# Linear attention on one core: the residual's mean and variance on ACT with summing passes, and a new split of the heads

## The chip, the core and the metric

The kernel runs on one core of a Trainium2 chip. The core has TensorE (PE: matrix products, which read the on-chip memory SBUF and write the banks of PSUM), VectorE (DVE), ScalarE (ACT: one function per instruction, applied to `scale * x + bias`) and GpSimd (POOL), and SyncE for transfers. Each engine works through its own list of instructions in order and waits on semaphores for what other engines deliver. The metric is the device time of one execution in microseconds; lower is better.

## The reference

A sequence of four sublayers over 8 sequences of 1024 tokens with 128 features in fp32, each followed by "add the residual and normalise". The change is in the third, causal linear attention with 16 heads of 8 features. Cut to what matters:

```python
def _layernorm(x, axis=-1, eps=1e-05):
    m = jnp.mean(x, axis=axis, keepdims=True)
    v = jnp.var(x, axis=axis, keepdims=True)
    return (x - m) / jnp.sqrt(v + eps)

def _L1_attn_ref(x, Wq, bq, Wk, bk, Wv, bv, Wo, bo):
    q = (x @ Wq.T + bq).reshape(B, S, H, hd).transpose(0, 2, 1, 3)   # k and v alike
    q = _phi(q); k = _phi(k)                                         # phi = elu + 1
    kv_cum = jnp.cumsum(k[..., :, None] * v[..., None, :], axis=2)
    k_cum = jnp.cumsum(k, axis=2)
    num = jnp.einsum('bhsd,bhsde->bhse', q, kv_cum)
    den = jnp.einsum('bhsd,bhsd->bhs', q, k_cum)
    out = num / (den[..., None] + EPS)
    out = out.transpose(0, 2, 1, 3).reshape(B, S, D)
    return out @ Wo.T + bo

x = _layernorm(x + _L0_attn_ref(x, ...), axis=-1)      # softmax attention in windows
x = _layernorm(x + _L0_ffn_ref(x, ...), axis=-1)
x = _layernorm(x + _L1_attn_ref(x, ...), axis=-1)      # the stage that is changed
x = _layernorm(x + _L1_ffn_ref(x, ...), axis=-1)       # gated feed-forward, 512 hidden
```

## The kernel before, in words

The 8192 tokens are 64 tiles of 128 tokens, 8 tiles to a sequence. `X` holds all of them in SBUF through the four stages. The order of the work is written out by hand, engine by engine, in functions of the same name: `batch3` is one sequence of the linear attention on each engine, the first and last sequence unrolled, the six between them a rolled loop. Each engine works on several tiles at once: in step t it does its part for tile t and, according to how far a part stands from the end of the pipeline, for tiles t-2 to t+4.

What happens to one tile t in the linear attention, with the lines of the kernel before:

1. ACT copies the tile (`stage_x3`, `xg`), PE transposes it, ACT reads it back (`read_x3`, `xT`), and PE projects it to q, k and v (`project3`, bank QKV).
2. ACT `features`: v is copied to `va` (L866) and `ex` = exp(qk - 1) is formed (L867). VectorE `elu` makes `phi` from `ex` and the bank (L1181).
3. GpSimd `products`: `kv`, for each of 16 heads the 8 x 9 products of k with v and a one, 1152 elements per token (L1556).
4. The running sum over tokens is a product with a triangular matrix on PE, in three parts of heads given by `SPLIT`. Part 0 is summed exactly, in fp32 from `kv` itself (L511). Parts 1 and 2 are summed from two rounded halves: ACT `round_kv` rounds them to `kvh` (L874), VectorE `low_kv` forms the rest `kvl` of part 1 (L1188), GpSimd `low_kv` that of part 2 (L1564), and PE adds both (L514). `upto` sums up to a token within the tile, `behind` adds the rest of the tile for the next tiles.
5. VectorE `attend` multiplies the sums with q (`prod`, L1198, three instructions), `finish` reduces them to numerators and denominators (L1207), ACT adds the epsilon (`denominators`, L889), and VectorE takes the reciprocal (L1213) and forms the quotient `o` (L1220).
6. PE transposes `o`, ACT reads it (`read_o3`), and PE projects it and adds the residual tile (`out_project3`, bank Y3).
7. The normalisation: ACT copies the sum to `z` (`read_z3`, L883). One step later VectorE takes mean and variance with bn_stats (L1210) and bn_aggr (L1216, behind a drain), within `finish`. GpSimd `scale3` turns them into scale and shift with four operations on one number per token (L1539 to L1542), and ACT `norm3` writes the tile back to `X` (L892).

In step t, ACT's order is: kvh of tile t+1, va and ex of t+2, oT of t-1, xT of t+3, norm of t-2, xg of t+4, z of t-1, denominators of t. VectorE's is: the products of t, phi of t+2, kvl of t+1, then `finish` of t with the statistics of t-1. GpSimd's is: kvl of t+1, kv of t+2, scale of t-1.

Behind the last tile stands the start of the feed-forward stage, whose first steps are interleaved with the end of this one: `gate_tanh`, `round_gated` (`hah`) on ACT, `gate` on VectorE, `low_gated` (`hal`, L1594) on GpSimd.

Of the kernel before, what the change touches and what calls it, by code (L numbers as in the profile page):

```python
# [35 lines left out]
ALU = mybir.AluOpType  # L36
ACT = mybir.ActivationFunctionType
# [16 lines left out]
EPS = 1e-5  # L54
EPS_LINEAR = 1e-6
QUAD = 32
SPLIT = [(0, 6), (6, 11), (11, 16)]


W4_UP, W4_H1 = 0, 2 * HIDDEN  # L60
# [90 lines left out]
def tile_of(X, t):  # L151

    return X[:, bass.ds(t, 1), :].rearrange("p a n -> p (a n)")


def build(nc, a, out):
    with ExitStack() as ctx:
# [108 lines left out]
        def st(name, shape, dt=F32):  # L266
            return own_stage.enter_context(nc.sbuf_tensor(name, shape, dt))
# [3 lines left out]
        for n, at, rows in (("w1T", W4_UP, P), ("w2T", W4_UP + HIDDEN, P), ("h1T", W4_H1, HIDDEN), ("h2T", W4_H2, HIDDEN)):  # L271
# [57 lines left out]
        den3 = st("den3", [P, HEADS])  # L329
        o3 = st("o3", [P, P])  # L330
        oT3 = st("oT3", [P, P])
        z3 = [st(f"z3{i}", [P, P]) for i in range(2)]
        rsg = [st(f"rsg{i}", [P, GT]) for i in range(2)]
        shiftg = [st(f"shiftg{i}", [P, GT]) for i in range(2)]
        mv3 = [st(f"mv3{i}", [P, 2]) for i in range(2)]
        st3 = st("st3", [P, 6])
        rs3 = [st(f"rs3{i}", [P, 1]) for i in range(2)]
        shift3 = [st(f"shift3{i}", [P, 1]) for i in range(2)]
        (l_xg, l_tr, l_xT, l_qkv, l_qread, l_phi, l_kv, l_kvh, l_kvl, l_kvl2, l_cum, l_ones, l_num, l_den, l_rec,
         l_read, l_yread, l_o, l_oT, l_oTs, l_y, l_z, l_stats, l_scale, x3_ready) = map(sem, (  # L340
            "l_xg", "l_tr", "l_xT", "l_qkv", "l_qread", "l_phi", "l_kv", "l_kvh", "l_kvl", "l_kvl2", "l_cum", "l_ones", "l_num", "l_den", "l_rec",
            "l_read", "l_yread", "l_o", "l_oT", "l_oTs", "l_y", "l_z", "l_stats", "l_scale", "x3_ready"))
# [421 lines left out]
        def _(act):  # L764
# [95 lines left out]
            def features(t, k):  # L860

                act.wait_ge(l_qkv, t + 1)
                wait(act, l_phi, t - 1)
                wait(act, l_kv, t - 1)
                qk = QKV[:, 0:2 * P].rearrange("p (c n) -> p c n", c=2)
                act.activation(va3[k % 2][:, :, 0:HD], QKV[:, 2 * P:3 * P].rearrange("p (h d) -> p h d", d=HD), ACT.Copy)  # L866
                act.activation(ex3[k % 2][:], qk, ACT.Exp, bias=minus[:, 0:1]).then_inc(l_qread, 1)  # L867

            def round_kv(t, k):
                act.wait_ge(l_kv, t + 1)  # L870

# [6 lines left out]
                wait(act, l_y, t)  # L878
                act.activation(oT3[:], OT[:, 0:P], ACT.Copy).then_inc(l_oTs, 1)

            def read_z3(t, i):
                act.wait_ge(l_y, t + 1)
                act.activation(z3[i][:], Y3[:, 0:P], ACT.Copy).then_inc(l_yread, 1)  # L883

            def denominators(t):

# [4 lines left out]
            def norm3(t, i):  # L891
                act.activation(tile_of(X, t), z3[i][:], ACT.Identity, bias=shift3[i][:, 0:1], scale=rs3[i][:, 0:1]).then_inc(x3_ready, 1)  # L892

            def norm_ffn(h, t):

# [7 lines left out]
            def batch3(n):  # L903
                for k in range(PER_BATCH):
                    t = PER_BATCH * n + k
                    if there(t + 1):
                        round_kv(t + 1, k + 1)
                    if there(t + 2):
                        features(t + 2, k + 2)
                    if there(t - 1):  # L910
                        read_o3(t - 1)
                    wait(act, l_scale, t - 1)
                    if there(t + 3):
                        read_x3(t + 3)
                    if there(t - 2):
                        norm3(t - 2, k % 2)
                    if there(t + 4):
                        stage_x3(t + 4, k)
                    if there(t - 1):
                        read_z3(t - 1, (k - 1) % 2)  # L920
                    denominators(t)
                    if isinstance(n, int) and n == 0 and k >= PER_BATCH // 2:
                        for j in range(2):
                            norm_ffn((k - GT) // 2, (2 * k + j) % GT)
                    if isinstance(n, int) and t == TILES - 4:
                        act.wait_ge(x3_ready, 2 * GT)
# [116 lines left out]
                batch3(n)  # L1043
            batch3(BATCH - 1)
            gate_tanh(0, 0)
            read_o3(TILES - 1)
            gate_tanh(0, 1)
            act.wait_ge(l_read, 3 * TILES)
            round_gated(0, 0)
            read_z3(TILES - 1, 1)  # L1050
            gate_tanh(0, 2)
            round_gated(0, 1)
            gate_tanh(0, 3)
            round_gated(0, 2)
            round_gated(0, 3)
            act.wait_ge(l_scale, TILES - 1)
            norm3(TILES - 2, 0)
            read_x4(1)
            stage_x(2, g_tr, g_xg)
            act.wait_ge(l_scale, TILES)  # L1060
            norm3(TILES - 1, 1)
            steps(0)
            with act.Fori(1, GROUPS - 3) as g:
                steps(g)
# [8 lines left out]
        def _(dve):  # L1073
# [124 lines left out]
                dve.tensor_tensor(prod[:, lo:hi], SUMS[part][:, 0:n * NE * HD].rearrange("p (h e d) -> p h e d", e=NE, d=HD),  # L1198
                                  q.unsqueeze(2).to_broadcast([P, n, NE, HD]), ALU.mult).then_inc(l_read, 1)

            def finish(t, k):


                quotient, residual, i = there(t), there(t - 1), (k - 1) % 2
                if quotient:
                    dve.wait_ge(l_read, 3 * t + 3)
                    dve.tensor_reduce(num, prod[:], AX.X, ALU.add).then_inc(l_num, 1)  # L1207
                if residual:
                    dve.wait_ge(l_yread, t)
# [7 lines left out]
                if quotient:
                    dve.wait_ge(l_rec, t + 1)
                    wait(dve, l_oT, t)
                    dve.tensor_tensor(o3[:].rearrange("p (h d) -> p h d", d=HD), num[:, :, 0:HD],  # L1220
                                      rec3[:].unsqueeze(2).to_broadcast([P, HEADS, HD]), ALU.mult).then_inc(l_o, 1)

            def batch3(n):
                for k in range(PER_BATCH):
                    t = PER_BATCH * n + k
                    attend(t, k, 0)
                    attend(t, k, 1)
                    attend(t, k, 2)
                    if there(t + 2):
                        elu(t + 2, k + 2)  # L1230
                    if there(t + 1):
                        low_kv(t + 1, k + 1)
                    if isinstance(n, int) and t == TILES - 1:
# [188 lines left out]
        def _(pool):  # L1422
# [225 lines left out]
```

## Time and profile before

| | |
|---|---|
| time, median of 3 runs | 1428.22 us (1425.16 to 1428.46) |
| the profiled execution's own time | 1428.14 us |
| its span in the profile | 1426.3 us |
| busy: PE, VectorE, ACT, GpSimd | 95%, 80%, 75%, 64% |
| granted TensorE clock, mean | 0.989 of full speed |
| the linear attention, VectorE's first to last reduction | 760.7 to 1063.2 us |

From the page, the busy tenths of 40 slices of 35.7 us each (9 is 90% or more); VectorE's row stands further down:

```profile
PE   6999999999999999998898999999998999999997
...
ACT  5999999999999999996564656565656777777774
POOL 2666666666666666665888999999973444344343
```

The first 18 slices are the softmax attention, the next three the short second stage, then come some nine slices of linear attention, and the last ten are the gated feed-forward. A timeline row gives the start in us, the duration in us, the engine, the line, the operation, what it writes and reads, how many instructions were merged, and in brackets how long the engine stood idle before and what ended that. Names carry no buffer numbers, so tiles of different steps read alike. Instructions of one engine overlap by some hundredths, so what one costs is better read from start to start than from its duration.

### The profile page before, as it was taken

The page shows a single profiled execution, that of the slowest core. Times are in us where ns is not written, and L with a number is a line of the kernel's source. Part 1 is how long each engine was busy: PE and PEld are TensorE (multiplying, and loading weights), DVE is VectorE, ACT ScalarE, POOL GpSimd, SP SyncE. Part 2 cuts the span into 40 slices and gives each one's busy share as a digit, 9 for nine tenths or more (in the row PEclk, how much of TensorE's full clock was granted, in tenths as well). Part 3 has the DMA queues.
Part 4 walks back from the last instruction along what each step waited for, and adds up shares of the span by engine and source line. Part 5 has one row for each costly group of instructions (what it writes and reads, how often), then busy time and mean ns, then how long its engine had stood idle before and what let it go on. Part 6 is the DMA issues. An engine that isn't in the chain of part 4 may idle for free.

```text
span 1426.3 us, 43240 instructions
## 1 busy us (share of the span) xinstructions
PE 1353.8 (95%) x13530; PEld 976.7 (68%) x13530; DVE 1143.8 (80%) x2843; ACT 1075.3 (75%) x2419; POOL 911.8 (64%) x1420
## 2 busy tenths in 40 slices
PE   6999999999999999998898999999998999999997
PEld 4677777776777767775565666666666888888885
DVE  6888888888888888886897999999994667667665
ACT  5999999999999999996564656565656777777774
POOL 2666666666666666665888999999973444344343
PEclk8999999999999999999999999999999999999999
DMA  3200000000000000000000000000000000000000
GB/s 99 69 15 14 12 15 11 15 11 15 11 15 13 13 15 11 15 11 2 0 1 2 1 1 0 0 0 0 0 1 1 8 15 12 10 15 12 10 15 23
DMA packets 32840, 18.04 MB, mean 13 GB/s; under 512 B 3616, under 2 KB 31392, under 8 KB 32800
## 3 DMA queue, kind: packets, MB, share of 16 engines
q1 hardware_dynamic: 31520, 16.94, 4.1%
q10 hardware_dynamic: 1280, 0.59, 0.1%
q8 instruction: 22, 0.36, 0.1%
q14 instruction: 18, 0.15, 0.0%
HBM read 13.33 MB, written 4.19 MB: 12 GB/s over the span
## 4 chain that ended last, share of the span: by engine, by line
PE 69%; DVE 18%; issue 4%; POOL 4%; ACT 2%; POOLq 2%; DVEq 1%; DMA 0%; ACTq 0%
PE bank L669 23%; PE bank L437 9%; PE bank L467 9%; DVE bank L1207 5%; PE bank L424 5%; DVE prod L1198 4%; PE bank L474 3%; PE bank L446 3%; PE bank L455 3%; DVE kvl L1188 3%; PE bank L410 2%; PE bank L412 2%; PE bank L411 2%; PE bank L487 2%; DVE phi L1181 1%
## 5 line engine op out<-in xcount | busy, mean ns | idle before, releaser
L1123 DVE TENSOR_REDUCE m<-bank 128x4 f32<-128x512 f32 x512 | 329.1, 684 | 62.7 <-PE bank L424 61.2
L805 ACT ACTIVATE probs<-bank 128x1024 f32<-128x1024 f32 x256 | 248.3, 1023 | 24.4 <-PE bank L455 24.4
L1461 POOL TENSOR_TENSOR kx<-kT,cst 128x512 fp32r<-128x512 f32 x128 | 133.0, 1039 | 126.6 <-ACT kT L781 114.0
L1594 POOL TENSOR_TENSOR hal<-gated,hah 128x512 fp32r<-128x512 f32 x64 | 82.1, 1295 | 177.9 <-ACT hah L1003 177.7
L787 ACT ACTIVATE qx<-bank,bqs,cst 128x128 f32<-128x128 f32 x512 | 191.9, 462 | 0.0
L424 PE MATMUL bank<-kx,qr 32*128 32x512 f32 x512 | 167.8, 637 | 5.0 <-DVE m L1123 1.3
L1556 POOL TENSOR_TENSOR kv<-va,phi 128x1152 f32<-128x1152 f32 x64 | 156.5, 2446 | 5.1 <-DVE phi L1181 4.8
L1012 ACT ACTIVATE hid<-bank,scol 128x512 f32<-128x512 f32 x128 | 88.4, 690 | 88.4 <-PE bank L669 88.2
L437 PE MATMUL bank<-qx,kT 32*128 32x512 f32 x1024 | 147.9, 643 | 0.0
L467 PE MATMUL bank<-probs,vz 128*32 128x128 f32 x4096 | 138.4, 276 | 5.9 <-DVE on L1138 1.9
L467 PEld LDWEIGHTS bank<-probs,vz 128*32 128x32 f32 x4096 | 104.3, 109 | 40.3 <-issue 21.7
L446 PE MATMUL bank<-mxT,pick_r 32*128 32x256 f32 x1024 | 129.8, 369 | 0.0
L511 PE MATMUL bank<-kv,cst 128*128 128x432 f32 x240 | 114.0, 557 | 10.9 <-DVE prod L1198 5.3
L1428 POOL TENSOR_TENSOR rs<-rs,half 128x1 f32<-128x1 f32 (+1 forms) x158 | 104.1, 659 | 12.5 <-POOL rs L1427 0.2
L446 PEld LDWEIGHTS bank<-mxT,pick_r 32*128 32x128 f32 x1024 | 74.3, 184 | 51.4 <-issue 42.6
L1364 DVE TENSOR_TENSOR hcl<-hid,hch 128x512 fp32r<-128x512 f32 x64 | 44.7, 698 | 79.3 <-ACT hch L1013 79.3
L669 PE MATMUL bank<-hah,w4h 128*128 128x512 f32 x256 | 103.5, 404 | 3.4 <-POOL hal L1594 3.4
L669 PE MATMUL bank<-hbh,w4h 128*128 128x512 f32 x256 | 103.1, 403 | 0.7 <-DVE hbl L1364 0.7
L669 PE MATMUL bank<-hal,w4h 128*128 128x512 f32 x256 | 101.7, 397 | 0.0
L669 PE MATMUL bank<-hbl,w4h 128*128 128x512 f32 x256 | 100.4, 392 | 0.0
L1198 DVE TENSOR_TENSOR prod<-bank,phi 128x360 f32<-128x360 f32 (+1 forms) x192 | 94.8, 548 | 2.6 <-issue 1.7
L1364 DVE TENSOR_TENSOR hbl<-hid,hbh 128x512 fp32r<-128x512 f32 x64 | 61.9, 967 | 35.2 <-ACT hbh L1013 34.6
(205 smaller groups left out, 3751.1 us busy)
## 6 DMA issues: line engine op xcount, KB each, us to landing
xTw<-in_xT SPq DMA_DIRECT2D x64, 64.0 KB, 1.8
X<-in_x SPq DMA_DIRECT2D x64, 64.0 KB, 1.8
out_y<-X SPq DMA_DIRECT2D x15, 256.0 KB, 2.3
w<-in_h1T SPq DMA_DIRECT2D x1, 1024.0 KB, 6.7
w<-in_h2T SPq DMA_DIRECT2D x1, 1024.0 KB, 10.2
cst<-in_cst SPq DMA_DIRECT2D x1, 392.0 KB, 3.5
w<-in_w3T SPq DMA_DIRECT2D x1, 256.0 KB, 2.9
w<-in_w1T SPq DMA_DIRECT2D x1, 256.0 KB, 3.1
```

Source lines behind the costliest of these rows:

```text
L424: pe.matmul(M[:, g % 2 * 512:(g % 2 + 1) * 512], qr[r][rows, :], kx[r][rows].rearrange("p j k -> p (j k)"), start=True, stop=True).then_in ...
L437: pe.matmul(S[:, g * 512:(g + 1) * 512], kT[r][rows, :], qx[r][rows].rearrange("p j q -> p (j q)"), start=True, stop=False)
L446: pe.matmul(S[:, g * 512 + a * 2 * P:g * 512 + (a + 1) * 2 * P], pick_r[rows, a, :], mxT[b][rows].rearrange("p e q -> p (e q)"), start=Fal ...
L467: mm = pe.matmul(O[g * QUAD:(g + 1) * QUAD, a * P:(a + 1) * P], vz[r][:, g, a, e * QUAD:(e + 1) * QUAD], probs[b][:, g, j, :], start=e == ...
L511: return pe.matmul(SUMS[0][:, 0:(hi - lo) * NE * HD], exact, kv[k % 4][:, lo:hi].rearrange("p h e d -> p (h e d)"), start=start, stop=True ...
L669: mm = pe.matmul(bank, w[i], x[j], start=c == 0 and n == 0, stop=c == len(pairs) - 1 and n == len(parts) - 1)
L787: last = act.activation(qx[r][:, j, :], PJ[:, 0:P], ACT.Identity, bias=bqs[b][:, j:j + 1], scale=cst[:, C_MQ + j:C_MQ + j + 1])
L805: act.activation(probs[b][:, 2 * half:2 * half + 2].rearrange("p g j q -> p (g j q)"), S[:, half * 1024:(half + 1) * 1024], ACT.Exp).then_ ...
L1123: dve.tensor_reduce(m32[b][:, g, 0:J], M[:, g % 2 * 512:(g % 2 + 1) * 512].rearrange("p (j k) -> p j k", k=P), AX.X, ALU.max, negate=True) ...
L1198: dve.tensor_tensor(prod[:, lo:hi], SUMS[part][:, 0:n * NE * HD].rearrange("p (h e d) -> p h e d", e=NE, d=HD), q.unsqueeze(2).to_broadcas ...
L1461: pool.tensor_tensor(kx[r][:], kT[r][:].unsqueeze(1).to_broadcast([P, J, P]), cst[:, C_MK:C_MK + J].unsqueeze(2).to_broadcast([P, J, P]), ...
L1556: pool.tensor_tensor(kv[k % 4][:], va3[k % 2][:].unsqueeze(3).to_broadcast([P, HEADS, NE, HD]), phi[k % 4][:, 1, :].rearrange("p (h d) -> ...
```

## The change

Four things, of which the diff follows.

- `SPLIT` becomes 4, 6 and 6 heads: part 0, summed exactly, loses two heads; the parts that are summed from high and low halves have twelve heads together instead of ten. kvh grows from 720 to 864 elements per token, both kvl from 360 to 432, the exact sums shrink from 432 to 288 columns.
- VectorE's bn_stats, drain and bn_aggr are gone. ACT's copy of z also gives the sum of each token over its features (`accum_out`), `negative_mean` makes the mean's negative from it, `squares` forms (z - mean)^2 with its sum, and `variance` divides and adds the epsilon.
- GpSimd's `scale3` keeps two operations of four: the power and the product with the negative mean.
- All this reaches over one step more: scale is for tile t-2, norm for tile t-3, and z has four buffers. At the stage's end the last two tiles' parts are written out between the feed-forward's first steps; GpSimd does tile 62's scale ahead of the first four hal products, and tile 63's behind them.

```diff
-SPLIT = [(0, 6), (6, 11), (11, 16)]
+SPLIT = [(0, 4), (4, 10), (10, 16)]
...
-            def read_z3(t, i):
+            def read_z3(t, i, z):
                 act.wait_ge(l_y, t + 1)
-                act.activation(z3[i][:], Y3[:, 0:P], ACT.Copy).then_inc(l_yread, 1)
+                act.activation(z3[z][:], Y3[:, 0:P], ACT.Copy, accum_out=sum3[i][:]).then_inc(l_yread, 1)
+
+            def negative_mean(t, i):
+                act.wait_ge(l_yread, t + 1)
+                act.activation(less3[i][:], sum3[i][:], ACT.Copy, scale=-1.0 / P).then_inc(l_less, 1)
+
+            def squares(t, i, z):
+                act.wait_ge(l_less, t + 1)
+                act.activation(sq3[:], z3[z][:], ACT.Square, bias=less3[i][:, 0:1], accum_out=squares3[i][:]).then_inc(l_squares, 1)
+
+            def variance(t, i):
+                act.wait_ge(l_squares, t + 1)
+                act.activation(var3[i][:], squares3[i][:], ACT.Identity, bias=eps[:, 0:1], scale=1.0 / P).then_inc(l_stats, 1)
...
                     if there(t + 1):
                         round_kv(t + 1, k + 1)
+                    if there(t - 2):
+                        squares(t - 2, k % 2, (k - 2) % 4)
                     if there(t + 2):
                         features(t + 2, k + 2)
+                    if there(t - 2):
+                        variance(t - 2, k % 2)
                     if there(t - 1):
                         read_o3(t - 1)
-                    wait(act, l_scale, t - 1)
+                    wait(act, l_scale, t - 2)
                     if there(t + 3):
                         read_x3(t + 3)
-                    if there(t - 2):
-                        norm3(t - 2, k % 2)
+                    if there(t - 3):
+                        norm3(t - 3, (k - 1) % 2, (k - 3) % 4)
...
                     denominators(t)
+                    if there(t - 1):
+                        negative_mean(t - 1, (k - 1) % 2)
...
             gate_tanh(0, 0)
+            squares(TILES - 2, 0, 2)
             read_o3(TILES - 1)
             gate_tanh(0, 1)
             act.wait_ge(l_read, 3 * TILES)
             round_gated(0, 0)
-            read_z3(TILES - 1, 1)
+            act.wait_ge(l_scale, TILES - 2)
+            norm3(TILES - 3, 1, 1)
+            read_z3(TILES - 1, 1, 3)
+            variance(TILES - 2, 0)
...
-            def finish(t, k):
-                quotient, residual, i = there(t), there(t - 1), (k - 1) % 2
...
-                if residual:
-                    dve.wait_ge(l_yread, t)
-                    dve.bn_stats(st3[:], z3[i][:])
...
-                if residual:
-                    dve.drain()
-                    dve.bn_aggr(mv3[i][:], st3[:]).then_inc(l_stats, 1)
...
-                pool.tensor_tensor(shift3[i][:], mv3[i][:, 0:1], minus[:], ALU.mult)
-                link(pool.tensor_tensor(rs3[i][:], mv3[i][:, 1:2], eps[:, 0:1], ALU.add))
-                link(pool.tensor_tensor(rs3[i][:], rs3[i][:], half[:, 0:1], ALU.pow))
-                pool.tensor_tensor(shift3[i][:], shift3[i][:], rs3[i][:], ALU.mult).then_inc(l_scale, 1)
+                link(pool.tensor_tensor(rs3[i][:], var3[i][:], half[:, 0:1], ALU.pow))
+                pool.tensor_tensor(shift3[i][:], less3[i][:], rs3[i][:], ALU.mult).then_inc(l_scale, 1)
...
-                    if there(t - 1):
-                        scale3(t - 1, (k - 1) % 2)
+                    if there(t - 2):
+                        scale3(t - 2, k % 2)
...
-            scale3(TILES - 1, 1)
...
+            scale3(TILES - 2, 0)
             low_gated(0)
+            scale3(TILES - 1, 1)
```

How the lists of instructions look in the rolled loop. ACT, one step of the kernel before (the ISA and REGISTER rows are steps of the sequencer):

```order
L874 ACTIVATE kvh<-kv 128x720
L866 ACTIVATE va<-bank 128x16x8
L867 ACTIVATE ex<-bank,minus 128x256
L879 ACTIVATE oT<-bank 128x128
L856 REGISTER_ALU
L858 ACTIVATE xT<-bank 128x128
L892 ISA
L892 ACTIVATE X<-z,shift,rs 128x128
L853 ISA
L853 ACTIVATE xg<-X 128x128
L883 ACTIVATE z<-bank 128x128
L889 ACTIVATE den<-bank,eps_linear 128x16
```

The same step of ACT after the change:

```order
L877 ACTIVATE kvh<-kv 128x864
L894 ACTIVATE sq,squares<-z,less 128x128
L869 ACTIVATE va<-bank 128x16x8
L870 ACTIVATE ex<-bank,minus 128x256
L898 ACTIVATE var<-squares,eps 128x1
L882 ACTIVATE oT<-bank 128x128
...
L886 ACTIVATE z,sum<-bank 128x128
L904 ACTIVATE den<-bank,eps_linear 128x16
L890 ACTIVATE less<-sum 128x1
```

Three instructions more: squares stands between kvh and va, var behind ex, less behind the denominators. The rows of xT, X and xg between oT and z are as before.

VectorE, from phi to the first product of the next tile, before:

```order
L1181 SCALAR_TENSOR_TENSOR phi<-ex,bank 128x256
L1188 TENSOR_TENSOR kvl<-kv,kvh 128x360
L1207 TENSOR_REDUCE bank<-prod 128x144
L1210 BN_STATS st<-z 128x6
L1213 RECIPROCAL rec<-den 128x16
L1216 BN_AGGR mv<-st 128x2
L1220 TENSOR_TENSOR o<-bank,rec 128x128
```

and after:

```order
L1209 SCALAR_TENSOR_TENSOR phi<-ex,bank 128x256
L1216 TENSOR_TENSOR kvl<-kv,kvh 128x432
L1231 TENSOR_REDUCE bank<-prod 128x144
L1233 RECIPROCAL rec<-den 128x16
L1236 TENSOR_TENSOR o<-bank,rec 128x128
```

Nothing stands between reduction, reciprocal and quotient any more, and kvl is a fifth longer.

## Rows read from the trace of the kernel before

**Rows 1.** The page's busy tenths, 40 equal slices of the span.

```profile
DVE  6888888888888888886897999999994667667665
```

**Rows 2.** The list of line L1207: count, ns min/median/max, first and last start.

```profile
L1207 DVE TENSOR_REDUCE bank<-prod x64: 1345/1348/1355, 760.7 to 1063.2; 128x144 f32<-128x1152 f32 x64
```

**Rows 3.** Timeline of VectorE, one tile: start us, us, engine, line, operation.

```profile
901.30 1.35 DVE L1207 TENSOR_REDUCE bank<-prod 128x144 f32<-128x1152 f32 x1
902.56 0.28 DVE L1210 BATCH_NORM_STATS2 st<-z 128x6 f32<-128x128 f32 x1
902.99 0.25 DVE L1213 RECIPROCAL rec<-den 128x16 f32<-128x16 f32 x1
903.33 0.18 DVE L1216 BATCH_NORM_AGGREGATE mv<-st 128x2 f32<-128x6 f32 x1
903.43 0.29 DVE L1220 TENSOR_TENSOR o<-bank,rec 128x128 f32<-128x128 f32 x1
...
905.04 0.41 DVE L1181 SCALAR_TENSOR_TENSOR phi<-ex,bank 128x256 f32<-128x256 f32 x1
905.37 0.74 DVE L1188 TENSOR_TENSOR kvl<-kv,kvh 128x360 fp32r<-128x360 f32 x1
906.03 1.35 DVE L1207 TENSOR_REDUCE bank<-prod 128x144 f32<-128x1152 f32 x1
```

**Rows 4.** Timeline of GpSimd, the same tile.

```profile
900.95 2.47 POOL L1556 TENSOR_TENSOR kv<-va,phi 128x1152 f32<-128x1152 f32 x1
903.60 0.19 POOL L1539 TENSOR_TENSOR shift<-mv,minus 128x1 f32<-128x1 f32 x1 [0.18 <-DVE mv L1216]
...
904.76 0.95 POOL L1564 TENSOR_TENSOR kvl<-kv,kvh 128x360 fp32r<-128x360 f32 x1
905.67 2.47 POOL L1556 TENSOR_TENSOR kv<-va,phi 128x1152 f32<-128x1152 f32 x1
```

**Rows 5.** Timeline of ACT, the same tile.

```profile
902.68 0.27 ACT L889 ACTIVATE den<-bank,eps_linear 128x16 f32<-128x16 f32 x1 [0.60 <-DVE bank L1207]
903.54 0.80 ACT L874 ACTIVATE kvh<-kv 128x720 fp32r<-128x720 f32 x1 [0.58 <-POOL kv L1556]
904.25 0.26 ACT L866 ACTIVATE va<-bank 128x128 f32<-128x128 f32 x1
904.40 0.47 ACT L867 ACTIVATE ex<-bank,minus 128x256 f32<-128x256 f32 x1
```

**Rows 6.** Timeline of VectorE, the stage's first tiles.

```profile
762.40 0.25 DVE L1213 RECIPROCAL rec<-den 128x16 f32<-128x16 f32 x1 [0.34 <-ACT den L889]
762.69 0.29 DVE L1220 TENSOR_TENSOR o<-bank,rec 128x128 f32<-128x128 f32 x1
...
764.67 0.42 DVE L1181 SCALAR_TENSOR_TENSOR phi<-ex,bank 128x256 f32<-128x256 f32 x1 [0.30 <-ACT ex L867]
765.01 0.53 DVE L1188 TENSOR_TENSOR kvl<-kv,kvh 128x360 fp32r<-128x360 f32 x1
```

**Rows 7.** Timeline of GpSimd, the stage's first tiles.

```profile
765.17 2.40 POOL L1556 TENSOR_TENSOR kv<-va,phi 128x1152 f32<-128x1152 f32 x1 [0.48 <-DVE phi L1181]
```

**Rows 8.** The list of line L1556, columns as in rows 2.

```profile
L1556 POOL TENSOR_TENSOR kv<-va,phi x64: 2173/2471/2484, 749.9 to 1053.8; 128x1152 f32<-128x1152 f32 x64
```

**Rows 9.** Groups by line and shape: count | busy us, mean ns | idle before.

```profile
L511 PE MATMUL bank<-kv,cst 128*128 128x432 f32 x240 | 114.0, 557 | 10.9 <-DVE prod L1198 5.3 <-issue 3.3
...
L781 ACT ACTIVATE kT<-bank,bq 128x128 f32<-128x128 f32 x128 | 47.0, 367 | 10.3 <-PE bank L412 6.2 <-DVE mxT L1129 3.8
...
L514 PE MATMUL bank<-kvl,upper_r 128*128 128x360 f32 x128 | 42.2, 330 | 0.0
...
L940 ACT ACTIVATE xs<-xs 128x1 f32<-128x1 f32 x8 | 1.6, 203 | 9.2 <-PE bank L567 9.2
```

**Rows 10.** Timeline of VectorE at an end of the rolled loop.

```profile
913.46 1.05 DVE L1198 TENSOR_TENSOR prod<-bank,phi 128x432 f32<-128x432 f32 x2 [0.27 <-issue]
```

**Rows 11.** Timeline of GpSimd at the stage's end.

```profile
1069.38 0.19 POOL L1539 TENSOR_TENSOR shift<-mv,minus 128x1 f32<-128x1 f32 x1 [2.66 <-DVE mv L1216]
```

More of the change, by code:

```diff
@@ L331, in build @@
         oT3 = st("oT3", [P, P])
-        z3 = [st(f"z3{i}", [P, P]) for i in range(2)]
+        z3 = [st(f"z3{i}", [P, P]) for i in range(4)]
         rsg = [st(f"rsg{i}", [P, GT]) for i in range(2)]
         shiftg = [st(f"shiftg{i}", [P, GT]) for i in range(2)]
-        mv3 = [st(f"mv3{i}", [P, 2]) for i in range(2)]
-        st3 = st("st3", [P, 6])
+        sq3 = st("sq3", [P, P])
+        sum3 = [st(f"sum3{i}", [P, 1]) for i in range(2)]
+        less3 = [st(f"less3{i}", [P, 1]) for i in range(2)]
+        squares3 = [st(f"squares3{i}", [P, 1]) for i in range(2)]
+        var3 = [st(f"var3{i}", [P, 1]) for i in range(2)]
         rs3 = [st(f"rs3{i}", [P, 1]) for i in range(2)]
@@ L339, in build @@
         (l_xg, l_tr, l_xT, l_qkv, l_qread, l_phi, l_kv, l_kvh, l_kvl, l_kvl2, l_cum, l_ones, l_num, l_den, l_rec,
-         l_read, l_yread, l_o, l_oT, l_oTs, l_y, l_z, l_stats, l_scale, x3_ready) = map(sem, (
+         l_read, l_yread, l_o, l_oT, l_oTs, l_y, l_z, l_less, l_squares, l_stats, l_scale, x3_ready) = map(sem, (
             "l_xg", "l_tr", "l_xT", "l_qkv", "l_qread", "l_phi", "l_kv", "l_kvh", "l_kvl", "l_kvl2", "l_cum", "l_ones", "l_num", "l_den", "l_rec",
-            "l_read", "l_yread", "l_o", "l_oT", "l_oTs", "l_y", "l_z", "l_stats", "l_scale", "x3_ready"))
+            "l_read", "l_yread", "l_o", "l_oT", "l_oTs", "l_y", "l_z", "l_less", "l_squares", "l_stats", "l_scale", "x3_ready"))
         own_stage.close()
@@ L889, in denominators, with norm3 @@
                 act.activation(den3[:].unsqueeze(2), num[:, :, HD:NE], ACT.Identity, bias=eps_linear[:, 0:1]).then_inc(l_den, 1)
-            def norm3(t, i):
-                act.activation(tile_of(X, t), z3[i][:], ACT.Identity, bias=shift3[i][:, 0:1], scale=rs3[i][:, 0:1]).then_inc(x3_ready, 1)
+            def norm3(t, i, z):
+                act.activation(tile_of(X, t), z3[z][:], ACT.Identity, bias=shift3[i][:, 0:1], scale=rs3[i][:, 0:1]).then_inc(x3_ready, 1)
             def norm_ffn(h, t):
@@ L919, in batch3 @@
                     if there(t - 1):
-                        read_z3(t - 1, (k - 1) % 2)
+                        read_z3(t - 1, (k - 1) % 2, (k - 1) % 4)
                     denominators(t)
+                    if there(t - 1):
+                        negative_mean(t - 1, (k - 1) % 2)
                     if isinstance(n, int) and n == 0 and k >= PER_BATCH // 2:
@@ L1049, in _ @@
             round_gated(0, 0)
-            read_z3(TILES - 1, 1)
+            act.wait_ge(l_scale, TILES - 2)
+            norm3(TILES - 3, 1, 1)
+            read_z3(TILES - 1, 1, 3)
+            variance(TILES - 2, 0)
             gate_tanh(0, 2)
             round_gated(0, 1)
+            negative_mean(TILES - 1, 1)
             gate_tanh(0, 3)
             round_gated(0, 2)
+            squares(TILES - 1, 1, 3)
             round_gated(0, 3)
-            act.wait_ge(l_scale, TILES - 1)
-            norm3(TILES - 2, 0)
+            variance(TILES - 1, 1)
             read_x4(1)
             stage_x(2, g_tr, g_xg)
+            act.wait_ge(l_scale, TILES - 1)
+            norm3(TILES - 2, 0, 2)
             act.wait_ge(l_scale, TILES)
-            norm3(TILES - 1, 1)
+            norm3(TILES - 1, 1, 3)
             steps(0)
@@ L1199, in attend, with finish @@
                                   q.unsqueeze(2).to_broadcast([P, n, NE, HD]), ALU.mult).then_inc(l_read, 1)
-            def finish(t, k):
-                quotient, residual, i = there(t), there(t - 1), (k - 1) % 2
-                if quotient:
-                    dve.wait_ge(l_read, 3 * t + 3)
-                    dve.tensor_reduce(num, prod[:], AX.X, ALU.add).then_inc(l_num, 1)
-                if residual:
-                    dve.wait_ge(l_yread, t)
-                    dve.bn_stats(st3[:], z3[i][:])
-                if quotient:
-                    dve.wait_ge(l_den, t + 1)
-                    dve.reciprocal(rec3[:], den3[:]).then_inc(l_rec, 1)
-                if residual:
-                    dve.drain()
-                    dve.bn_aggr(mv3[i][:], st3[:]).then_inc(l_stats, 1)
[L1217 to L1221, printed above, removed]
+            def finish(t):
+                dve.wait_ge(l_read, 3 * t + 3)
+                dve.tensor_reduce(num, prod[:], AX.X, ALU.add).then_inc(l_num, 1)
+                dve.wait_ge(l_den, t + 1)
+                dve.reciprocal(rec3[:], den3[:]).then_inc(l_rec, 1)
+                dve.wait_ge(l_rec, t + 1)
+                wait(dve, l_oT, t)
+                dve.tensor_tensor(o3[:].rearrange("p (h d) -> p h d", d=HD), num[:, :, 0:HD],
+                                  rec3[:].unsqueeze(2).to_broadcast([P, HEADS, HD]), ALU.mult).then_inc(l_o, 1)
             def batch3(n):
@@ L1234, in batch3 @@
                         low_x(0)
-                    finish(t, k)
+                    finish(t)
             V2 = psum[2]
@@ L1404, in _ @@
             gate(0, 1)
-            finish(TILES, 0)
             gate(0, 2)
@@ L1581, in _ @@
             batch3(0)
-            LINKS = 2 * PER_BATCH
+            LINKS = PER_BATCH
             with pool.Fori(1, BATCH - 1) as n:
```

## The prediction

> **What bounds the kernel now.** I read the page first (busy shares and tenths): the change touches only the linear attention, and there the tenths of VectorE stand at 9 [rows 1]. The list of one line, VectorE's reduction over the head products, gives that stage's length: it runs once for each of 64 tiles and starts at 760.7 us first and at 1063.2 us last [rows 2]. So 302.5 us hold 63 periods of 4.80 us, and a change of 0.1 us in the period is 6.3 us in the kernel.
>
> Then the timeline of one tile in mid-stage, engine by engine. VectorE [rows 3] goes from one reduction (901.30) to the next (906.03) in 4.73 us. From start to start: reduction to reciprocal 1.69, to the aggregation 0.34, to the quotient 0.10, over the three head products to phi 1.61, to kvl 0.33, to the next reduction 0.66. The reciprocal waits for the denominators, which ACT starts at 902.68, just behind the reduction, and ends at 902.95 [rows 5]: 0.04 later the reciprocal starts. bn_stats (902.56, 0.28) lies wholly in that wait and costs nothing today. GpSimd [rows 4] goes from kv (900.95) to kv (905.67) in 4.72 us; it is nearly as full, but it waits 0.18 us for VectorE's mean and variance, so it follows. ACT stood idle for 0.58 us before kvh, until kv was there [rows 5].
>
> That is one loop. A second one crosses the engines, and the reader has to put it together from starts and ends, because in it no engine is full: kv on GpSimd 2.47; to kvh on ACT 0.12 (903.42 to 903.54); kvh to va 0.71 and va to ex 0.15, start to start; ex itself 0.47; to phi on VectorE 0.04; phi 0.41; to the next kv on GpSimd 0.08 [rows 3 to 6]. (0.04 is taken from denominators to reciprocal; 0.08 from 765.09, the end of phi in rows 6, to kv at 765.17 in rows 7.) Sum 4.45 us. Against 4.73 it has 0.28 us to spare: today ex is done at 904.87 and VectorE takes phi up at 905.04, when its products let it.
>
> **The change, part by part.**
>
> VectorE. bn_stats goes: nothing, since the denominators end the wait as before. bn_aggr and the drain ahead of it go: the reciprocal is followed by the quotient 0.29 us later in the first tile, which has no residual [rows 6], against 0.44 (902.99 to 903.43) [rows 3]. That is 0.15 off. The head products split as 4, 6, 6 heads instead of 6, 5, 5: as many elements in as many instructions, so nothing. kvl covers 6 heads instead of 5: a fifth more, 0.11 on its short form of 0.53 [rows 6] or 0.15 on the 0.74 of mid-stage [rows 3]. VectorE's own loop is then 4.73 - 0.15 + 0.11 to 0.15, which is 4.69 to 4.73: as long as now. What the change takes from VectorE, the larger kvl gives back.
>
> GpSimd. Of four small operations the minus and the plus eps go; the whole group now takes 1.16 us (903.60 to 904.76) [rows 4]. It stood between kv and kvl. But kvl needs kvh, and kvh starts 0.12 behind the end of kv and takes 0.80 plus its growth, 0.12: ready at 1.04 or more behind kv. Most of what the shorter group gives is thus waited away. kvl itself grows by a fifth of its 0.91, 0.18. The loop kv, kvh, kvl is 2.47 + 0.12 + 0.92 + 0.04 + 1.09 = 4.64, under 4.73.
>
> PE. Two heads leave the exact sums, two passes of 557 ns for 432 columns (2.6 ns a column), for the rounded ones, two of about 330 for 360 (1.8 ns a column) [rows 9]. So PE has less to do, both in the sums up to a tile and in those behind it, and the project that feeds ACT's va comes no later. No new bound there; I give it nothing, since PE isn't in the second loop.
>
> ACT. kvh grows by 144 elements: (803 - 203) / 719 = 0.83 ns each from its row and that of one element [rows 5, 9], so 0.12 us. The plain copy of z now also sums; negative_mean stands behind the denominators; variance behind ex. All these lie where ACT has room: between ex and the denominators it waits for VectorE. negative_mean is on one element (0.20) and starts behind the denominators at the end of the reduction; 902.68 + 0.27 + 0.20 is 903.15, and kvh starts at 903.54. But squares stands between kvh and va, in the second loop, with nothing to hide it. Its shape is that of the copy with a bias per partition, 367 ns [rows 9]. Less the 0.09 by which neighbours overlap (kvh runs 0.80, va starts 0.71 behind it) that is 0.28 from start to start. To this comes a, the price of writing the sum out, which no row of before shows. Lower end 0, if it goes along. Upper end 0.29: a small operation of its own, 0.20 [rows 9], and the overlap of 0.09 lost. I take 0.11: a one-element operation, overlapped like its neighbours (0.20 - 0.09), the row it is nearest to.
>
> Second loop: 4.45 + 0.12 + 0.28 + 0.11 = **4.96 us**, more than VectorE's 4.73. It becomes the bound; VectorE then waits 0.25 us or more for ex before each phi. The extra gaps at the ends of the rolled loop (VectorE 0.27 us without work at 913.46 [rows 10], which lift the mean from 4.73 to 4.80) fall into that slack, so I count 4.96 flat: 0.16 over 4.80, times 63, is 10 us. If they don't, 0.07 x 63 = 4 us come on top.
>
> kv's 2.47 in this sum needs a look. In the new rhythm kv follows phi at once, and kvl on VectorE starts 0.16 ahead of kv, as in the first tiles: kvl at 765.01, 0.53 long, kv at 765.17 with 2.40 [rows 6, 7]. The shortest kv of the stage is 2.17, the median 2.47 [rows 8]. So an overlap of 0.37 us cost kv 0.23. A kvl of 0.64 overlaps 0.48 and would give 2.47 at the same rate. The bounds are 2.40 and 2.47 + 0.04.
>
> Here the Trainium skill, page "SBUF — State Buffer", section "Who interferes with whom", says that a VectorE instruction with two SBUF inputs contends with a GpSimd instruction that reads SBUF, and that "Issue order, not op shape, decides who blocks". The trace agrees that kvl kept its 0.53 and kv, issued second, paid; whether it is blocked for the whole overlap is the last rival below.
>
> The end of the stage. POOL waits 2.66 us there for the last mean and variance ahead of the hal products [rows 11]; the new order puts only tile 62's scale there, and tile 63's behind the four. But that scale now waits for variance, which ACT issues behind the last z, and ACT has a norm more ahead of z. I put it at 0, between 1 us gained and 1 us lost. The DMA queues are not moved.
>
> Sum: profiled execution 1428.1 us (the median of the runs shown is 1428.2, the same) + 10 = **1438 us**. With the lower end of a: 4.85, +3 us, 1431. With the upper end: 5.14, +21 us, 1449.
>
> **The rivals.**
>
> VectorE stays the bound and gets faster. For it: phi and kvl no longer meet GpSimd's kvl, so VectorE's kvl has its short form: 0.45 to the reduction [rows 6] plus 0.11 instead of 0.66, which makes its loop 4.73 - 0.15 - 0.10 = 4.48; and were kv at 2.17, without the overlap, the second loop would be 4.66 at my a and 4.55 at a = 0. Then 4.66, -9 us, 1419; with half of it, 1424. It decides as soon as kv plus squares cost 0.23 us less than I say. Against it: kvl starts directly behind phi, where kv does too; nothing keeps them apart.
>
> The second loop ends at about what is there now. a near 0 and kv at 2.40: 4.78 to 4.85, -1 to +3 us, 1427 to 1431. For it: the sum is built of starts and ends read to some hundredths, and it is only 0.16 over 4.80.
>
> kv blocked for the whole of VectorE's kvl: 2.17 + 0.48 = 2.65, the loop 5.14, +21 us, 1449. Against it: 0.23 for 0.37 in rows 6 to 8. It is what the rule of the skill's page, taken strictly, would make.
>
> **How the numbers follow.** Second loop as computed: 0.57. About as now: 0.21. VectorE's loop, faster: 0.17. Blocked kv: 0.05. Within 0.3% (4.3 us, about what a measurement of this kernel can tell) lie periods from 4.73 to 4.87. The second case lies there, the forecast's own lower edge too, but for a period at 4.85 or under a must be nothing. Faster 0.17, same 0.22, slower 0.61. Range 1421 to 1449, which leaves out half of the fast rival and the far end of a; the likeliest case's own range is 1431 to 1449.
>
> **What would show it.** Right: phi on VectorE with an idle gap ended by ex, in nearly every tile and not in 4; kv ended into by phi, and no 0.18 wait for a mean; the period between reductions at 4.85 to 5.05; squares 0.39 long, va 0.39 or so behind it; VectorE's tenths down to 8. Wrong: va right behind squares at under 0.25, kv under 2.3, or VectorE without gaps and a period under 4.75. If the gap stands before kvl on GpSimd or before the denominators on ACT, another loop took over and the step on squares fails.

## The result: 12.5 us slower, and the profile after

| | before | after |
|---|---|---|
| median | 1427.95 us (4 runs, 1425.16 to 1428.46) | 1440.40 us (4 runs, 1439.27 to 1441.56) |
| ratio | | 1.0089, 95% interval 1.0076 to 1.0102 |
| span of the profiled execution | 1426.3 us | 1437.5 us |
| first to last reduction on VectorE | 302.5 us [rows 2] | 314.7 us |
| one period, mean / mid-stage | 4.80 / 4.73 us | 5.00 / 4.97 us |

The forecast was 1438 us and a period of 4.96. The stage grew by 12.2 us, the span of the profiled execution by 11.2, so the change's cost lies in the stage. The list of the reduction's line after, as in [rows 2]:

```profile
L1231 DVE TENSOR_REDUCE bank<-prod x64: 1348/1354/1355, 761.2 to 1075.9; 128x144 f32<-128x1152 f32 x64
```

The page's busy tenths. VectorE had nines in this stage [rows 1]; now mostly eights, while ACT went from fives and sixes to sevens:

```profile
DVE  6888888888888888886897888888885666566565
ACT  5999999989999999996555777777777777777774
```

The chain that ended last, in order of time (start us, us, what), for one period in mid-stage. "issue" is time in which the engine's own instruction ran without a wait of its own in view; here, after kvh, it is kvh's run up to squares. POOLq and ACTq are the engines' sequencers:

```profile
904.62 0.12 ACT kvh L877
904.74 0.71 issue
905.45 0.48 ACT sq L894 x2
905.93 0.06 ACT va L869
906.00 0.47 ACT ex L870
906.49 0.43 DVE phi L1209
906.95 0.04 POOLq L104
906.98 0.08 issue
907.08 2.40 POOL kv L1569
```

The reader sees a closed ring: kvh, squares, va, ex, phi, kv, and back to kvh, once in 4.97 us. VectorE's reduction and products, which set the pace before, aren't in it. From start to start: kvh to squares 0.83, squares to va 0.39, va to ex 0.16, ex 0.46, to phi 0.03, phi 0.42, to kv 0.17, kv 2.40, to kvh 0.11. Sum 4.97. (For ex, phi and kv it is the duration, and the gap behind it stands by itself.) VectorE's own work is the period less its gap before phi: 4.97 - 0.44 = 4.53.

What stood under that on VectorE, the same tile:

```profile
906.49 0.42 DVE L1209 SCALAR_TENSOR_TENSOR phi<-ex,bank 128x256 f32<-128x256 f32 x1 [0.44 <-ACT ex L870]
906.83 0.60 DVE L1216 TENSOR_TENSOR kvl<-kv,kvh 128x432 fp32r<-128x432 f32 x1
907.35 1.35 DVE L1231 TENSOR_REDUCE bank<-prod 128x144 f32<-128x1152 f32 x1
```

phi waits 0.44 us for ex. The list of waits of the 100 us from 860 on (us in total, times, longest) has this row, with 19 such waits, where that of before has none:

```profile
DVE phi L1209 <- ACT ex L870: 8.9, 19, 0.9
```

GpSimd now waits twice in a tile, for kvh and for phi, and no longer for a mean ([rows 4] had 0.18 us for it):

```profile
905.62 1.12 POOL L1577 TENSOR_TENSOR kvl<-kv,kvh 128x432 fp32r<-128x432 f32 x1 [0.35 <-ACT kvh L877]
907.08 2.40 POOL L1569 TENSOR_TENSOR kv<-va,phi 128x1152 f32<-128x1152 f32 x1 [0.33 <-DVE phi L1209]
```

And ACT, where squares stands, with the sum's read as a row of its own:

```profile
905.45 0.39 ACT L894 ACTIVATE sq<-z,less 128x128 f32<-128x128 f32 x1
905.75 0.18 ACT L894 ACTIVATION_READ_ACCUMULATOR sq<-z,less 128x1 f32 x1
905.84 0.26 ACT L869 ACTIVATE va<-bank 128x128 f32<-128x128 f32 x1
```

### The profile page after: what moved, and what is told of

Its sections match the earlier page's. It is cut to its first block, busy times and chain, and to the rows that moved or that the text cites. A ratio compares the mean times of both kernels' runs of the same rounds, so it can differ in the third digit from the quotient of the medians.

```text
span 1437.5 us, 43204 instructions
## 1 busy us (share of the span) xinstructions
PE 1360.1 (95%) x13530; PEld 977.4 (68%) x13530; DVE 1108.7 (77%) x2715; ACT 1127.3 (78%) x2739; POOL 907.6 (63%) x1292
## 4 chain that ended last, share of the span: by engine, by line
PE 71%; POOL 12%; ACT 5%; issue 5%; DVE 4%; POOLq 2%; DMA 0%; ACTq 0%; DVEq 0%
PE bank L672 22%; PE bank L440 9%; PE bank L470 9%; POOL kv L1569 8%; PE bank L427 5%; PE bank L477 3%; PE bank L449 3%; PE bank L458 3%; PE bank L413 2%; PE bank L415 2%; PE bank L414 2%; PE bank L490 2%; ACT sq L894 2%; ACT ex L870 2%; DVE phi L1209 1%
## 5 line engine op out<-in xcount | busy, mean ns | idle before, releaser
L1569 POOL TENSOR_TENSOR kv<-va,phi 128x1152 f32<-128x1152 f32 x64 | 152.9, 2389 | 25.2 <-DVE phi L1209 24.4
L1443 POOL TENSOR_TENSOR rs<-rs,half 128x1 f32<-128x1 f32 (+1 forms) x158 | 104.1, 659 | 12.5 <-POOL rs L1442 0.2
L1226 DVE TENSOR_TENSOR prod<-bank,phi 128x432 f32<-128x432 f32 (+1 forms) x192 | 94.8, 548 | 2.6 <-PE bank L517 1.5
L514 PE MATMUL bank<-kv,cst 128*128 128x288 f32 x240 | 85.1, 437 | 5.8 <-issue 3.1
L1231 DVE TENSOR_REDUCE bank<-prod 128x144 f32<-128x1152 f32 x64 | 86.6, 1353 | 0.0
```

Of the source, the lines that this page charges most:

```text
L1443: last = pool.tensor_tensor(r[:, 0:count], r[:, 0:count], half[:, 0:count], ALU.pow)
L1569: pool.tensor_tensor(kv[k % 4][:], va3[k % 2][:].unsqueeze(3).to_broadcast([P, HEADS, NE, HD]), phi[k % 4][:, 1, :].rearrange("p (h d) -> ...
```

## Experiments

The times are medians; the kernel before had 1427.7 us in the runs beside the first four, 1427.5 beside the next four and 1427.1 beside the last. Periods are the stretch from first to last reduction divided by 63, and in brackets from reduction to reduction in mid-stage.

### 1. Squares behind ex

```diff
                     if there(t + 1):
                         round_kv(t + 1, k + 1)
-                    if there(t - 2):
-                        squares(t - 2, k % 2, (k - 2) % 4)
                     if there(t + 2):
                         features(t + 2, k + 2)
+                    if there(t - 2):
+                        squares(t - 2, k % 2, (k - 2) % 4)
```

> The changed kernel with squares moved behind va and ex on ACT; the same instructions, nothing else. If the loop kv, kvh, squares, va, ex, phi, kv sets the period (4.97 us now, 0.39 of it squares with its sum), that loop falls to 4.58 us. VectorE alone has 4.53 us of work per tile and GpSimd's loop kv, kvh, kvl, kv about 4.58, up to 0.2 more if the two kvl meet again. So 4.58 to 4.78 us a tile, 1416 to 1429 us, likeliest 1420. If instead ACT simply has too much to do per tile, the place does not matter and it stays at 1437 to 1441.

Measured: 1425.36 us, ratio to before 0.9989 (0.9977 to 1.0000), 15 us faster than the changed kernel. Period 4.77 (4.75). The same instructions in another order: ACT's load was not the cost, the place was. But of the 0.39 us only 0.22 came back. VectorE and GpSimd in mid-stage:

```profile
904.42 0.42 DVE L1209 SCALAR_TENSOR_TENSOR phi<-ex,bank 128x256 f32<-128x256 f32 x1
904.76 0.76 DVE L1216 TENSOR_TENSOR kvl<-kv,kvh 128x432 fp32r<-128x432 f32 x1
```

```profile
903.94 1.12 POOL L1577 TENSOR_TENSOR kvl<-kv,kvh 128x432 fp32r<-128x432 f32 x1 [0.36 <-ACT kvh L877]
905.01 2.54 POOL L1569 TENSOR_TENSOR kv<-va,phi 128x1152 f32<-128x1152 f32 x1
```

```profile
903.92 0.47 ACT L870 ACTIVATE ex<-bank,minus 128x256 f32<-128x256 f32 x1
```

phi has no gap in brackets any more, but it still follows ex: it starts at 904.42, 0.03 behind ex's end. And GpSimd's kvl (903.94 to 905.06) still runs when VectorE's kvl starts at 904.76, and that one takes 0.76 instead of 0.60; kv, which now lies under it for longer, takes 2.54 instead of 2.40. So two rings are left, and they are equally long. One goes kv, kvh, GpSimd's kvl, kv: 2.54 + 0.12 + 0.92 + 0.09 + 1.07 = 4.74. The other is that of the changed kernel without squares, with the 0.14 that kv has gained: 4.97 - 0.39 + 0.14 = 4.72, and read from this trace 4.75. The trace doesn't tell them apart.

### 2. The statistics alone

```diff
-SPLIT = [(0, 4), (4, 10), (10, 16)]
+SPLIT = [(0, 6), (6, 11), (11, 16)]
```

> The changed kernel with the heads split 6, 5, 5 as before: the statistics alone. By the cross-engine loop only kvh's 0.12 us matters in it: 4.97 becomes 4.85 us, 63 times 0.12 is 7.6 us, so 1433 us. If the larger kvl and kvh were what made the kernel slower and the statistics cost nothing, it would be at 1428 or under. If the split does not matter at all, 1440.

Measured: 1425.27 us, ratio 0.9986 (0.9977 to 0.9996). The expectation was 8 us too high. Period 4.78 (4.77): not 0.12 but 0.20 less than with the new split.

```profile
905.00 0.42 DVE L1209 SCALAR_TENSOR_TENSOR phi<-ex,bank 128x256 f32<-128x256 f32 x1 [0.32 <-ACT ex L870]
905.34 0.53 DVE L1216 TENSOR_TENSOR kvl<-kv,kvh 128x360 fp32r<-128x360 f32 x1
```

```profile
905.59 2.32 POOL L1569 TENSOR_TENSOR kv<-va,phi 128x1152 f32<-128x1152 f32 x1 [0.50 <-DVE phi L1209]
```

The ring is the same (phi waits 0.32 for ex), kvh is 0.12 shorter, and kv takes 2.32 instead of 2.40. VectorE's kvl of 0.53 overlaps kv for 0.28 us here, that of 0.60 for 0.35. So the larger kvl on VectorE seems to have a second price, paid on GpSimd. Run 8 tests that.

In mid-stage this kernel's period is still above that of before, 4.77 against 4.73; its mean is below, 4.78 against 4.80. The gaps at the ends of the rolled loop put 0.07 on the mean before, and 0.01 here.

### 3. The split alone

The kernel before, with `SPLIT = [(0, 4), (4, 10), (10, 16)]`.

> The kernel before with the heads split 4, 6, 6: the split alone, mean and variance still on VectorE. The cross-engine loop would be 4.45 + 0.12 us and not bound; VectorE's own 4.73 grows by kvl's 0.11 to 0.15, so 4.84 to 4.88 us a tile, 1435 to 1438 us. GpSimd would be close behind. If kvl's growth is hidden, 1428; if the lighter sums on PE were worth something, under 1428.

Measured: 1440.68 us, ratio 1.0096 (1.0079 to 1.0113); as slow as the whole change. Period 5.02 (4.97), above the 4.84 to 4.88 expected.

```profile
903.05 0.98 DVE L1188 TENSOR_TENSOR kvl<-kv,kvh 128x432 fp32r<-128x432 f32 x1
903.95 1.35 DVE L1207 TENSOR_REDUCE bank<-prod 128x144 f32<-128x1152 f32 x1
```

```profile
902.44 1.12 POOL L1564 TENSOR_TENSOR kvl<-kv,kvh 128x432 fp32r<-128x432 f32 x1
903.52 2.55 POOL L1556 TENSOR_TENSOR kv<-va,phi 128x1152 f32<-128x1152 f32 x1
```

There is no gap before phi, and the chain that ended last stays on VectorE but for the denominators: it bounds, as before. But kvl takes 0.98, not 0.74 plus a fifth: it lies under GpSimd's kvl until 903.56, for 0.51 us. From kvl to the reduction are 0.90 us against 0.66 [rows 3], which is the whole growth from 4.73 to 4.97.

### 4. Squares without its sum

Leaves out part of the computation: the variance comes from one square.

```diff
-act.activation(sq3[:], z3[z][:], ACT.Square, bias=less3[i][:, 0:1], accum_out=squares3[i][:]).then_inc(l_squares, 1)
+act.activation(sq3[:], z3[z][:], ACT.Square, bias=less3[i][:, 0:1]).then_inc(l_squares, 1)
...
-act.activation(var3[i][:], squares3[i][:], ACT.Identity, bias=eps[:, 0:1], scale=1.0 / P).then_inc(l_stats, 1)
+act.activation(var3[i][:], sq3[:, 0:1], ACT.Identity, bias=eps[:, 0:1], scale=1.0 / P).then_inc(l_stats, 1)
```

> The changed kernel, but squares writes no sum, and the variance is taken from the first square alone, so one accumulator read per tile is gone from the loop. Where it stands it costs 0.10 us from start to start, so 4.87 us a tile and 6 us less: 1434. If the read is hidden behind its neighbours, 1440; if it also holds up what follows by its whole 0.19 us, 1428.

Measured: 1435.20 us, 1.0059 (1.0042 to 1.0076). Period 4.92 (4.88).

```profile
905.25 0.39 ACT L894 ACTIVATE sq<-z,less 128x128 f32<-128x128 f32 x1
905.54 0.26 ACT L869 ACTIVATE va<-bank 128x128 f32<-128x128 f32 x1
```

squares to va is 0.29 instead of 0.39. The read of the sum costs 0.10 us in place, 5 of the kernel's 12 us.

### 5. Both: squares behind ex and the old split

> The changed kernel with squares behind ex and the old split 6, 5, 5. The statistics alone ran at 4.77 us a tile with squares, 0.39, in the cross-engine loop: that loop falls to 4.38. VectorE has 4.45 us of work, up to 0.2 more if its kvl meets GpSimd's; PE's list of one tile takes 4.5 us from the first behind to the last transpose. So 4.50 to 4.65 us a tile, 1408 to 1418 us. If the place of squares only mattered with the larger split, 1425 as with the old split and squares in its place.

Measured: **1416.97 us**, 0.9928 (0.9911 to 0.9944), 23 us under the changed kernel and 10.5 under the one before. Period 4.65 (4.61). Now PE bounds: between the ends of the rolled loop the chain that ended last lies on PE alone, 4.61 us for a tile, from one output projection (L539) to the next:

```profile
888.40 0.23 PE bank L539
...
893.02 0.23 PE bank L539
```

ACT's va starts just behind PE's project (L504), and phi waits for the ex behind va, in 18 tiles of the 100 us from 860 on:

```profile
904.61 0.66 PE bank L504 x2
905.27 0.02 issue
905.29 0.28 ACT va L869
```

```profile
905.97 0.42 DVE L1209 SCALAR_TENSOR_TENSOR phi<-ex,bank 128x256 f32<-128x256 f32 x1 [0.16 <-ACT ex L870]
```

The expectation had PE's list at 4.5 us; it is 4.61, and the time lies near the upper end of the range.

### 6. Features ahead of kvh

As 5, and in `batch3` of ACT `features(t + 2)` ahead of `round_kv(t + 1)`.

> As the run before it (squares behind, old split), and features ahead of kvh on ACT, so that neither kvh nor squares stands between kv and the next ex. If ex's place still matters, it is faster than that run, at most down to PE's 4.5 us a tile, 1408 us. If kvh, later by va and ex (0.5 us), holds up GpSimd's kvl instead, the loop kv, kvh, kvl is 4.2 + 0.5 = 4.7 and it comes out slower than that run, about 1421 us.

Measured: 1466.27 us, 1.0277 (1.0260 to 1.0294), far above both expectations. Period 5.43 (5.30). ACT, then PE:

```profile
904.47 0.28 ACT L869 ACTIVATE va<-bank 128x128 f32<-128x128 f32 x1 [1.59 <-PE bank L504]
904.64 0.47 ACT L870 ACTIVATE ex<-bank,minus 128x256 f32<-128x256 f32 x1
905.00 0.81 ACT L877 ACTIVATE kvh<-kv 128x720 fp32r<-128x720 f32 x1
...
906.41 0.26 ACT L882 ACTIVATE oT<-bank 128x128 f32<-128x128 f32 x1
```

```profile
906.73 0.23 PE L539 MATMUL bank<-b,ones_b 128*128 128x128 bf16 x1 [0.69 <-ACT oT L882]
```

A third ring, which neither expectation had: PE waits for oT, which now stands behind ex, kvh, squares and variance; then come its output projection, the sums and the project of the next tile, and ACT waits 1.59 us for that at va, with everything that is behind it.

### 7. VectorE's kvl in the wait for the denominators

As 5, and on VectorE `low_kv(t + 1)` moves from ahead of the reduction to between reduction and reciprocal.

> Squares behind ex, old split, and VectorE's kvl behind the reduction, in the 0.34 us in which VectorE waits for the denominators. VectorE's work falls to about 4.15 us a tile and its kvl no longer starts together with GpSimd's kvl. By that the period falls to PE's 4.5 us, 1408 us or a little under. Against it: PE's sums up to the next tile need kvl, which is there 1.3 us later; if PE waits for it, the project that feeds va comes later and the period is 4.6 to 4.8, 1414 to 1427 us.

Measured: 1484.95 us, 1.0406 (1.0389 to 1.0424). Period 5.73 (5.68). VectorE, GpSimd, PE, ACT:

```profile
902.62 1.57 DVE L1216 TENSOR_TENSOR kvl<-kv,kvh 128x360 fp32r<-128x360 f32 x1
```

```profile
901.62 2.18 POOL L1569 TENSOR_TENSOR kv<-va,phi 128x1152 f32<-128x1152 f32 x1 [2.91 <-DVE phi L1209]
```

```profile
904.24 0.43 PE L517 MATMUL bank<-kvh,upper_r 128*128 128x360 f32 x1 [0.80 <-DVE kvl L1216]
```

```profile
906.02 0.28 ACT L869 ACTIVATE va<-bank 128x128 f32<-128x128 f32 x1 [1.30 <-PE bank L504]
```

kvl takes 1.57 us: it starts in the midst of kv and ends 0.39 us behind kv's end at 903.80. PE waits for it, and va for PE, as the second expectation had it, only that the blocked kvl made it far worse. Behind phi, where kvl stood, it starts in front of kv and isn't held.

### 8. The same kvh, VectorE's kvl as before

The changed kernel with `SPLIT = [(0, 4), (4, 9), (9, 16)]`.

> The changed kernel with the heads split 4, 5, 7: kvh stays at 12 heads, but VectorE's kvl is back at 5 and GpSimd's at 7. The larger split cost the loop 0.20 us a tile, of which kvh's length explains 0.12. If the other 0.08 is kv, held up by VectorE's longer kvl (2.40 against 2.32 us), kv falls back to 2.32 and the period to 4.89 us, 1435 us. GpSimd's own loop would be 2.32 + 0.11 + 0.92 + 0.09 + 1.25 = 4.69 and not bound. If kv's length has nothing to do with VectorE's kvl, 1440.

Measured: 1435.32 us, 1.0053 (1.0036 to 1.0069). Period 4.95 (4.89).

```profile
904.68 0.53 DVE L1216 TENSOR_TENSOR kvl<-kv,kvh 128x360 fp32r<-128x360 f32 x1
```

```profile
904.94 2.31 POOL L1569 TENSOR_TENSOR kv<-va,phi 128x1152 f32<-128x1152 f32 x1 [0.19 <-DVE phi L1209]
```

kv is at 2.31, as with the old split, though GpSimd's kvl and ACT's kvh are long. The second price of the split is the longer hold of VectorE's kvl on kv.

### 9. Squares behind ex, split 5, 5, 6

> Squares behind ex, heads split 5, 5, 6 instead of 6, 5, 5. With 6, 5, 5 it ran at 4.65 us a tile, with va held up by PE in mid-stage (0.2 to 0.4 us). Moving one head (72 columns) out of the exact sums takes PE about 0.12 us less per tile; VectorE's kvl stays at 5 heads, GpSimd's and ACT's grow by one (0.17 and 0.06 us), its loop kv, kvh, kvl to about 4.46. If PE's list is what bounds, 4.53 to 4.60 us a tile, 1410 to 1414 us. If the loop through ACT is, 4.65 + 0.06, 1421 us.

Measured: 1417.06 us, 0.9929 (0.9913 to 0.9946), the same as run 5. Period 4.64 (4.59). Neither expectation holds: in mid-stage va waits for nothing on PE any more, but GpSimd's longer kvl now reaches into VectorE's:

```profile
906.02 0.42 DVE L1209 SCALAR_TENSOR_TENSOR phi<-ex,bank 128x256 f32<-128x256 f32 x1
906.36 0.67 DVE L1216 TENSOR_TENSOR kvl<-kv,kvh 128x360 fp32r<-128x360 f32 x1
```

0.67 instead of 0.53. kv in turn lies longer under VectorE's kvl and is back at 2.47:

```profile
888.18 2.47 POOL L1569 TENSOR_TENSOR kv<-va,phi 128x1152 f32<-128x1152 f32 x1
891.72 1.12 POOL L1577 TENSOR_TENSOR kvl<-kv,kvh 128x432 fp32r<-128x432 f32 x1 [0.30 <-ACT kvh L877]
892.79 2.47 POOL L1569 TENSOR_TENSOR kv<-va,phi 128x1152 f32<-128x1152 f32 x1
```

From kv to kvl 3.54, from kvl to kv 1.07: the ring kv, kvh, kvl is 4.61. As in run 1, phi starts 0.03 us behind ex (905.99 and 906.02), so the ring through ex is as long, and VectorE, whose products end at 906.02, has next to no slack either. Which of the three bounds a given tile isn't settled. One head moved took the wait on PE away and put as much contention in its place.

## Why the prediction was right, and where not

- **The bound moves to the ring through three engines**: shown, by the chain and by run 1. VectorE's gap for ex is 0.44, where "0.25 us or more" was forecast, because VectorE's own work is shorter than was said (below).
- **Its length, 4.96**: measured 4.97, but as a sum of errors that cancel. kv was put at 2.47 and took 2.40. The gap from phi to kv was put at 0.08, from the unrolled first tiles; in the rolled loop it is 0.17, with 0.04 of POOL's sequencer in it. The later start of kv, and a kvl of 0.60 instead of 0.64, are why the two overlap for 0.35 instead of 0.48 us.
- **squares 0.28 and its sum 0.11**: 0.29 and 0.10 (run 4). The sum's read is an instruction of its own, 0.187 us long, overlapped like its neighbours. The row of one element was the right one to go by.
- **VectorE's own loop "as long as now", 4.69 to 4.73**: wrong for the changed kernel, where it is 4.53, and harmless only because this loop doesn't bound. bn_aggr and the drain gave the 0.15 (reciprocal to quotient is 0.29 now). But kvl to reduction is 0.52 instead of 0.66, not 0.77 to 0.81: six heads cost 0.07 more than five (0.60 against 0.53), not 0.11, and GpSimd's kvl has ended before VectorE's starts. The sum for kv took kvl in that short form, the sum for VectorE's loop the long one.
- **The same step, for the split**: kvl's growth was priced at 0.11 to 0.15; where the two kvl overlap it is 0.24 (run 3), 0.07 for the head and 0.17 for the longer overlap. The mis-sized term was contention, taken to grow by a fifth, as kvl does; it grows with the overlap.
- **The bubbles at the loop's ends fall into the slack**: mostly. The mean is 0.03 us over mid-stage instead of 0.07, which makes 2 us that the sum hadn't.
- **The end of the stage at 0**: from the last reduction to the feed-forward's first gelu, 14.6 us before (1063.20 to 1077.83) and 14.9 after (1075.89 to 1090.79). POOL now stands idle for 6.33 us ahead of the hal products, not for mean and variance but for variance on ACT.
- **PE has less to do, worth nothing**: right for this change; with squares out of the ring and the old split PE bounds (run 5).
- The rival of the blocked kv was nearer in mechanism than in size: kv is held for the overlap less 0.14 us (last section), and the overlap was 0.35, not 0.48. The fast rival had its first half right, VectorE's kvl in its short form (its loop of 4.48 came out at 4.53). It fell by the second: kv met that kvl and took 2.40 in the median tile, not 2.17. Of the rival "about as now", kv at 2.40 came true, a near 0 didn't.

So the total of 4.96 is in part luck, and so is the nearness of 1438 to 1440.4.

What the prediction didn't see is which half of the change costs. Against the kernel before: statistics alone -2.4 us, split alone +13.0, both +12.5. With the statistics on ACT the split costs 15 us. 13 of them lie in the period, 0.20 us longer, of which 0.12 are kvh's length and 0.08 kv's; the profiled executions differ by another 1.0 us ahead of the first reduction and 1.3 behind the last, whose cause stays open. The two halves don't add up, because each moves another ring: the split lengthens VectorE's own list and the ring through ACT both, the statistics trade one for the other.

## What to carry to other kernels

When no engine is full after a change, add up the ring that goes across the engines, from start to start along the waits, and compare it with each engine's own work; an instruction placed between two members of the ring lengthens it by its whole time from start to start, and the same one a place further doesn't, down to where the next ring or engine takes over. Here that was one call moved by one place, worth 15 us. And whoever splits such work between VectorE and GpSimd should look at which of the two starts first and how long the other then stands, not only at the lengths.

## What the runs showed of the hardware

VectorE's kvl and GpSimd's kv or kvl, all of them `TENSOR_TENSOR` with two inputs in SBUF, hold each other up, and the one that starts second pays. The cases fit one rule: its growth is the overlap less about 0.14 us.

| second, and its length when free | overlap with | overlap, us | growth, us | run |
|---|---|---|---|---|
| kv, 2.18 (runs 6 and 7) | VectorE's kvl | 0.27 | 0.13 | 8 |
| | | 0.28 | 0.14 | 2 |
| | | 0.35 | 0.22 | changed kernel |
| | | 0.37 | 0.22 | before, [rows 6, 7] |
| | | 0.44 | 0.29 | before, [rows 3, 4] |
| | | 0.51 | 0.37 | 3 |
| VectorE's kvl of 6 heads, 0.60 | GpSimd's kvl | 0.30 | 0.16 | 1 |
| | | 0.51 | 0.38 | 3 |
| VectorE's kvl of 5 heads, 0.53 | GpSimd's kvl | 0.34 | 0.21 | before, [rows 3, 4] |
| | kv | 1.18 | 1.04 | 7 |
| GpSimd's kvl of 5 heads, 0.95 | VectorE's kvl | 0.48 | 0.34 | 6 |

In run 7 the kv that started first kept its 2.18. The Trainium skill, page "SBUF — State Buffer", section "Who interferes with whom", states that the port pair shared by the two engines is an exclusive lock, and that a VectorE instruction with two SBUF inputs contends with a GpSimd instruction that reads SBUF. The runs agree: the growth rises with the overlap one for one, as under a lock, but for the 0.14 us. Where in the overlap those lie, the runs don't show.

An ACT instruction with a sum is followed by ACTIVATION_READ_ACCUMULATOR, 0.19 us long; where others follow directly it adds 0.10 us from start to start (run 4 against the changed kernel).
